# The opening of a two-layer cross-attention and feed-forward kernel: order of the first splits, where the second batch's queries and the last layer's keys are computed, and who issues the copies

## The chip, the core and the metric

One core of a Trainium2 chip, with its TensorE, VectorE, ScalarE, GpSimd and SyncE and the DMA queues that the last three issue to. The metric is the device time of one execution in microseconds; the median of three runs is shown.

## The reference

Four blocks follow each other, each added to x of shape (2, 512, 128), float32: a cross attention of 16 heads of width 8 over 154 context tokens with two masks, a self attention (causal) with a mixture of four expert networks, a second cross attention with 16 query heads and 4 key heads, and a mixture of eight experts with a shared one. What the change touches comes from the first and the third block:

```python
q = (query @ Wq.T + bq)...      # first block, query = layernorm(x)
k = (key @ Wk.T + bk)...        # key = value = ctx_1024, 154 tokens
att = q k^T / sqrt(d)
att = where(pad_mask == 0, -1e9, att); att = where(subsq_mask == 0, -1e9, att)
out = softmax(att) @ v
...
K = (k @ W_k)...                # third block: 4 key heads, the same context
```

## The kernel before

Every attention is cut into items of one batch and four heads: eight items in each of the three attentions. An item's score is computed twice. First, queries on the rows (`s_job`, L1015), of which VectorE takes the negative maxima (L1452); after four heads it splits them into three bfloat16 parts (`split_max`, L1463 to L1466), TensorE transposes them (`maxima`, L1053), ScalarE copies them to `nrows` (L770) and issues a small DMA which puts them into the query stack `QA` as extra rows (L773). Second, the transposed scores (`t_job`, from L1055), from which ScalarE takes the exponent (L760), and `pass_v` multiplies by the values.

Float32 queries and keys are held as three bfloat16 parts each. ScalarE writes the float32 result (`f32T`) and its high part (`hi_part`, L732), VectorE the other two (`split`, L1440 to L1442), and copies from SBUF to SBUF (`stack_dmas`, L431) place the parts in `QA`, `KS` or `K1` as a stack of 96 rows. Such a step has an index k: `SP_K0` the keys and `SP_Q0[0]`, `SP_Q0[1]` the queries of the two batches in the first attention, `SP_K1` the last attention's keys. Each has half 0 and half 1 (heads 0 to 7 and 8 to 15), nine copies a half. `by_pool` says which of the nine GpSimd issues; SyncE issues the others. For `SP_K0` and `SP_Q0[0]` it is half of them (for queries 5 of 9), for `SP_Q0[1]` and `SP_K1` none. SyncE's order is: loads, keys, first queries, four loads of late weights, rows of ones, second queries (L431, 18 copies), more rows of ones (L508), small loads, last keys.

The order of the work is written out by hand, the same for each engine: `run_slots` goes through numbered slots. A slot of an early item holds two score jobs, with the maximum of each on VectorE. Slots -7 to -4 hold the scores of item 0, slots -3 to 0 those of item 1, and the transposed scores of item 0 start at slot 0; an item takes four slots. Beside the slots run generators, each with a pair (first, until): it makes a step at the end of each slot from `first` on, and one in the middle of each slot between `first` and `until`, both excluded. The queries of a batch are `prep_cross0(b)`, with the same number of yields on each engine: statistics (VectorE), scale (ScalarE), normalising (VectorE, L1425), transposes (TensorE, L1002), copy to `yT` (ScalarE, L715), projection (TensorE, L1147), bias and high part (ScalarE, L793, L732), split (VectorE). Masks are transposed in steps at -5 (L1370, L1373) and copied by ScalarE (L968).

Before the slots, TensorE multiplies the context by the keys' weights of both layers (L1341, L1342), transposes and projects the first batch, computes the values (L1351 to L1356), and then does all of the second batch's queries (`run_all(second)`). VectorE makes the masks (L1699 to L1706) around the split of the first queries and normalises the second batch between. `START_QUERIES1` is (0, 0) and used by VectorE alone: its split of the second queries comes in slot 2. The score banks are 3, 4 and 7; bank 7 (`CTX_BANK`) first holds the last layer's keys, so the third score job waits for `f32_ready` of `SP_K1`.

Of the kernel before, what the change touches and what calls it, by code (L numbers as in the profile page):

```python
# [43 lines left out]
P = 128  # L44
B, S, D = 2, 512, 128
H, HD = 16, 8
KV = 4
SC = 154
# [27 lines left out]
SP_K0, SP_Q0, SP_K1, SP_SELF, SP_Q1 = 0, (1, 2), 3, 4, 8  # L76
# [59 lines left out]
SELF_START, CROSS1_START = 7, 1000  # L136


START_MASKS, START_QUERIES1, START_KEYS1, START_WEIGHTS = (-5, 0), (0, 0), (9, 0), (3, 0)
START_SELF = [(19, 32), (34, 48)]  # L140
START_FFN0 = (52 + SELF_START, 0)
START_HIDDEN = (4 * 2 * ITEMS + SELF_START, 0)
# [35 lines left out]
def run_slots(slots, attention_slot, between):  # L178


    for slot in slots:
        halves = attention_slot(slot)
        next(halves)
        for (first, halves_until), work in between:
            if first < slot < halves_until:
                next(work, None)
        run_all(halves)
        for (first, _), work in between:
            if slot >= first:
                next(work, None)  # L190


def run_all(work):
    for _ in work:
        pass


def build(nc, early, late, consts, vecs, bs1, ws2, b2, bs2, bv, rscale, pad_mask, sub_mask, x, out):
    with ExitStack() as ctx:
# [3 lines left out]
        def sem(name):  # L203
            return ctx.enter_context(nc.semaphore(name))
# [72 lines left out]
        def bank(b, rows=P, n=512, at=0):  # L277
            return PS[0:rows, b, at:at + n]
# [4 lines left out]
        def W(name, chunk=0, n=D):  # L283
            src, (at, size) = (we, EARLY[name]) if name in EARLY else (wl, LATE[name])
            n = min(n, size)
            return src[:, at + chunk * n:at + chunk * n + n]
# [5 lines left out]
        def V(name):  # L292
            i = VECS.index(name)
            return vec[:, i:i + 1]
# [12 lines left out]
        ctxT = we[:, 0:B * SC]  # L307
        T_BANKS, S_BANKS, PV_BANK = (0, 1), (3, 4, 7), 5
        SIDE = (2, 6)
        OUT_BANKS = (PV_BANK, SIDE[0])  # L310
        CTX_BANK = S_BANKS[2]


        in_x, in_early, in_const, in_vec, in_bv = sems("in_x", B), sem("in_early"), sem("in_const"), sem("in_vec"), sem("in_bv")
# [3 lines left out]
        pool_fills, fill_pieces = sem("pool_fills"), sem("fill_pieces")  # L318
        ones_ready = sem("ones_ready")
        stack_fill = sem("stack_fill")  # L320
        ctx_mm, ctx_v, rest1_ready = sem("ctx_mm"), sem("ctx_v"), sem("rest1_ready")
        mask_ready, maskt_mm, maskt_ready = sem("mask_ready"), sem("maskt_mm"), sem("maskt_ready")
        stacked = [sems(f"stacked_{half}", N_SPLITS) for half in range(2)]
        stacked_by_pool = [sems(f"stacked_by_pool_{half}", N_SPLITS) for half in range(2)]
# [73 lines left out]

        def by_pool(k, part, other):

            if k in (SP_Q0[1], SP_K1):
                return False
            if k >= SP_SELF:
                return part != other and (part, other) != (2, 0)
            return (part + other + on_q_side(k)) % 2 == 1
# [170 lines left out]
        def _(pool):  # L576
# [46 lines left out]
            def self_stacks(b):  # L623
                for group in self_copies(b, True):
                    for copies in group:
                        stack_dmas(pool, *copies)
# [10 lines left out]

            normed = [0]
            pool.wait_ge(pool_fills, fills[0])
            self_stacks(0)  # L640
            rows_of_self(0)
            pool.wait_ge(ctx_v, 1)
# [32 lines left out]
        def _(act):  # L675
# [97 lines left out]
                    nc.scalar.dma_start(QAv[STACK:TOP, b, 4 * g:4 * g + 4, :].rearrange("p h (t c) -> p (h t) c", c=P),  # L773
                                        nrows[:, M % 2, :]).then_inc(max_rows[M % 2], 16)

            def keys_of_context(k, done, src, rows, bias):
                act.wait_ge(ctx_mm, done)
                dst = f32T[0:rows, f32_slot(k), 0:B * SC]
                if bias is None:
                    nc.scalar.activation(dst, src, ACT.Copy).then_inc(f32_ready, 1)  # L780
                else:
                    nc.scalar.activation(dst, src, ACT.Identity, bias=bias).then_inc(f32_ready, 1)
                hi_part(k, rows, B * SC)
# [171 lines left out]
            first, second = prep_cross0(0), prep_cross0(1)  # L955
            for _ in range(2):
                next(first)
            keys_of_context(SP_K0, 1, bank(0, P, B * SC), P, V("x0_bk"))
            act.wait_ge(vec_scaled, 1)
            for _ in range(3):  # L960
                next(first)
            run_all(second)
            keys_of_context(SP_K1, 2, bank(CTX_BANK, KV * HD, B * SC), KV * HD, None)

            def masks():
                for b in range(B):
                    act.wait_ge(maskt_mm, b + 1)
                    nc.scalar.activation(msk_t[:, b, :], bank16(T_BANKS[b]), ACT.Copy).then_inc(maskt_ready, 1)  # L968
                    yield

            run_slots(FIRST_SLOTS, attention_slot, [(START_MASKS, masks()), (START_SELF[0], prep_self(0)), (START_SELF[1], prep_self(1)),
                                              (START_FFN0, ffn0_in(0))])
            run_ffn0(hidden, outputs, attention_slot, ffn0_in(1), prep_cross1(0))
            exp_table()
# [14 lines left out]
        def _(pe):  # L989
# [25 lines left out]
            def s_job(N, hh, k):  # L1015
                layer, b, g = place(N)
                h = 4 * g + hh
                if h % HALF == k == 0:
                    wait_stacked(pe, q_split(layer, b), h // HALF)
                    if layer == CROSS0 and b == 0:  # L1020
                        wait_stacked(pe, SP_K0, h // HALF)
                    if layer == SELF:
                        wait_stacked(pe, SP_SELF + 2 * b + 1, h // HALF)
                        pe.wait_ge(pool_fills, FILL_ALL)
                        pe.wait_ge(consts_cast, 2)
                    if layer == CROSS1:
                        wait_stacked(pe, SP_K1, 0)
                ts, w = s_jobs(layer)[k]
                sj = s_index(N, hh, k)
                bk = S_BANKS[sj % 3]  # L1030
                if S_BANKS[sj % 3] == CTX_BANK and sj < 3:
                    pe.wait_ge(f32_ready, SP_K1 + 1)
                if sj >= 3:
                    pe.wait_ge(s_max, sj - 2)
                for i, t in enumerate(ts):
                    q = QAv[0:STACK, b, h, P * t:P * t + P]
                    if layer == SELF:
                        keys = KSv[0:STACK, b, h, 0:w]
                    elif layer == CROSS0:
                        keys = K0[0:STACK, h, SC * b:SC * b + SC]  # L1040
                    else:
                        keys = K1[0:STACK, g, SC * b:SC * b + SC]
                    last = mm(bank(bk, P, w, w * i), q, keys, start=True, stop=layer == CROSS1)  # L1043
                    if layer == CROSS0:
                        last = mm(bank(bk, P, w, w * i), ident_b[:, :], msk[:, b, t, :], start=False, stop=True)  # L1045
                    if layer == SELF:
                        last = mm(bank(bk, P, P, P * t), ident_b[:, :], causal_b[:, :], start=False, stop=True)  # L1047
                last.then_inc(s_mm, 1)
# [290 lines left out]

            pe.wait_ge(in_early, 16)  # L1340
            mm(bank(0, P, B * SC), W("x0_k"), ctxT, start=True, stop=True).then_inc(ctx_mm, 1)  # L1341
            mm(bank(CTX_BANK, KV * HD, B * SC), W("x1_k"), ctxT, start=True, stop=True).then_inc(ctx_mm, 1)  # L1342
            pe.wait_ge(in_const, 16)
            first, second = prep_cross0(0), prep_cross0(1)
            for _ in range(5):
# [9 lines left out]
                    mm(PS[rows, PV_BANK, at0 + D:at0 + 2 * D], rest, W("x0_v"), start=True, stop=True)  # L1355
                    last = mm(PS[rows, T_BANKS[1], at1 + KV * HD:at1 + 2 * KV * HD], rest, W("x1_v"), start=True, stop=True)  # L1356
            last.then_inc(ctx_mm, 1)
            run_all(second)

            pe.wait_ge(consts_cast, 1)  # L1360
            pe.wait_ge(f32_ready, SP_K0 + 1)
# [2 lines left out]
            def masks():  # L1364
                for b in range(B):
                    pe.wait_ge(mask_ready, b + 1)
                    if b == 1:
                        pe.wait_ge(ctx_v, 1)
                    for t in range(TB):
                        tr(bank16(T_BANKS[b])[:, P * t:P * t + P], msk[:, b, t, 0:P], ident_b[:, :])  # L1370
                    for t in range(TB):
                        for i in range(4):
                            last = tr(bank16(T_BANKS[b])[KR * i:KR * i + KR, S + P * t:S + P * t + P], msk[:, b, t, CR:SC], ident_b[:, :])  # L1373
                    last.then_inc(maskt_mm, 1)
                    yield

            def first_hidden():
                for k in range(len(H_BANKS)):
                    hidden(0, k)
                    yield  # L1380

            run_slots(FIRST_SLOTS, attention_slot, [(START_MASKS, masks()), (START_SELF[0], prep_self(0)), (START_SELF[1], prep_self(1)),
                                                    (START_FFN0, ffn0_in(0)), (START_HIDDEN, first_hidden())])
            run_ffn0(hidden, outputs, attention_slot, ffn0_in(1), prep_cross1(0), ahead=len(H_BANKS))
            pe.wait_ge(y_used, NT)
# [19 lines left out]
        def _(dve):  # L1405
# [286 lines left out]
            for i in range(4):  # L1692
# [2 lines left out]
            link(nc.vector.memset(V1[:, :, :, HD], 1.0))  # L1695
            next(second)

            dve.wait_ge(in_mask, 32)
            nc.vector.tensor_scalar(sub_z, sub_i, 0.0, NEG, ALU.is_equal, ALU.mult)  # L1699
            link(nc.vector.tensor_scalar(pad_z, pad_i.rearrange("p (b k) -> p b k", b=B), 0.0, NEG, ALU.is_equal, ALU.mult))  # L1700
            nc.vector.tensor_tensor(msk[:, 0, :, :], sub_z, pad_z[:, 0, :].unsqueeze(1).to_broadcast([P, TB, SC]), ALU.min)\
                .then_inc(mask_ready, 1)
            run_all(first)
            for _ in range(2):
                next(second)
            nc.vector.tensor_tensor(msk[:, 1, :, :], sub_z, pad_z[:, 1, :].unsqueeze(1).to_broadcast([P, TB, SC]), ALU.min)\  # L1706
                .then_inc(mask_ready, 1)

            dve.wait_ge(ctx_mm, 3)
            dve.wait_ge(in_bv, 16)  # L1710
            bias = bv_b[:, :].rearrange("p (h d) -> p h d", d=HD)
            for b in range(B):
# [15 lines left out]
            last.then_inc(ctx_v, 1)  # L1728

            def keys1():  # L1730
                split(SP_K1, KV * HD, B * SC)
                yield
                nc.vector.tensor_copy(causal_b[:, :], C("causal"))
                nc.vector.tensor_copy(causal_tb[:, :], C("causal_t"))
                nc.vector.tensor_copy(spread_b[:, :], C("spread")[0:3 * E1, :]).then_inc(consts_cast, 1)
                yield
# [110 lines left out]
```

## Time and profile before

| | us |
|---|---|
| median of 3 runs | 379.64 (376.87 to 379.65) |
| the profiled execution | 372.18 |
| its span | 370.4 |
| TensorE busy (matmul) | 307.2 (83%) |
| VectorE busy | 217.7 (59%) |
| ScalarE busy | 195.6 (53%) |
| GpSimd busy | 82.3 (22%) |
| mean granted TensorE clock | 0.949 of 2.4 GHz |

The profiled execution is one of its own, shorter than the three others. The busy shares are means over stages; in the chain that ended last TensorE has 56%, VectorE 18%, ScalarE 11% and DMA 7%. The page's line of granted clock, in 40 slices of 9.26 us, starts 9, 8, 6, 9: TensorE is at half clock for part of the second and third slice.

### The profile page before, as it was taken

Reading aid. Unit: us, or ns where it says so; the run is one execution under the profiler, and the core shown is the slowest. Engines: PE = TensorE matmul, PEld = TensorE weight load, DVE = VectorE, ACT = ScalarE, POOL = GpSimd, SP = SyncE. Lnnn points to the kernel's source line nnn. Section 1 sums busy time; section 2 is a strip of 40 time slices with the busy share of each in tenths; the row PEclk is TensorE's granted clock in tenths of the full one; section 3 lists DMA queues with packets and bytes.
Section 4 is the critical chain, followed back from the end, with each engine's and each line's share of the span. In section 5 each row is a group of like instructions: output and inputs, shape, how many; then the busy total and the mean of one; then the engine's idle time right before and its main releaser. Section 6 shows DMA issues by size and latency. Waiting matters only on the chain.

```text
span 370.4 us, 6103 instructions
## 1 busy us (share of the span) xinstructions
PE 307.2 (83%) x2146; PEld 165.7 (45%) x2172; DVE 217.7 (59%) x691; ACT 195.6 (53%) x423; POOL 82.3 (22%) x149
## 2 busy tenths in 40 slices
PE   4487999898659799999878877998986889888986
PEld 1365545443225444554443233483483344443645
DVE  5967776745495977777755113006147777852653
ACT  3243544487115756666467538358553565557450
POOL 7896000007800490000100001050641600000000
PEclk9869999999868999999999999999995799999999
DMA  7492310003600270000000000000310310000001
GB/s 223 129 300 94 86 41 19 5 0 102 158 0 1 74 170 19 3 1 3 2 1 5 0 2 0 0 2 0 90 37 4 96 38 3 3 1 0 3 0 57
DMA packets 15823, 16.44 MB, mean 44 GB/s; under 512 B 5093, under 2 KB 13842, under 8 KB 15794
## 3 DMA queue, kind: packets, MB, share of 16 engines
q1 hardware_dynamic: 10826, 10.84, 9.7%
q0 software_dynamic: 3744, 4.93, 5.6%
q10 hardware_dynamic: 1224, 0.30, 0.4%
q8 instruction: 17, 0.28, 0.3%
q14 instruction: 12, 0.10, 0.1%
HBM read 4.78 MB, written 0.52 MB: 14 GB/s over the span
## 4 chain that ended last, share of the span: by engine, by line
PE 56%; DVE 18%; ACT 11%; DMA 7%; issue 5%; ACTq 1%; SPq 1%; POOL 0%; DVEq 0%; POOLq 0%
PE PS L1107 8%; PE PS L1043 8%; DMA QA<-nrows 5%; DVE nmax L1452 5%; PE PS L1239 5%; PE PS L1257 4%; PE PS L1096 3%; PE PS L1071 3%; ACT PR L760 3%; PE PS L1002 2%; PE PS L1118 2%; PE PS L1235 2%; PE PS L1314 2%; PE PS L1045 2%; PE PS L1076 2%
## 5 line engine op out<-in xcount | busy, mean ns | idle before, releaser
L1452 DVE TENSOR_REDUCE nmax<-PS 128x2 f32<-128x308 f32 (+4 forms) x256 | 112.9, 478 | 59.4 <-PE PS L1047 26.1
L760 ACT ACTIVATE PR<-PS 128x512 f32<-128x512 f32 x208 | 96.1, 498 | 58.3 <-PE PS L1072 28.3
L1043 PE MATMUL PS<-KS,QA 96*128 96x154 bf16 (+4 forms) x256 | 64.6, 284 | 11.9 <-DVE nmax L1452 7.9
L431 POOL DMA_DIRECT2D QA<-parts x50 | 28.5, 576 | 100.1 <-ACT parts L732 97.9
L1043 PEld LDWEIGHTS PS<-KS,QA 96*128 96x128 bf16 x256 | 26.0, 102 | 47.1 <-DVE nmax L1452 29.6
L1071 PE MATMUL PS<-QA,KS 128*128 128x384 bf16 (+3 forms) x116 | 33.3, 292 | 6.3 <-ACT PR L760 4.6
L1047 PE MATMUL PS<-causal_b,ident_b 128*128 128x128 bf16 x128 | 29.7, 233 | 0.0
L1072 PE MATMUL PS<-causal_tb,ident_b 128*128 128x128 bf16 x128 | 27.7, 218 | 2.2 <-ACT PR L760 1.7
L1107 PE MATMUL PS<-PR,VS 128*9 128x512 f32 (+3 forms) x256 | 23.2, 435 | 1.4 <-ACT O L746 1.4
L1045 PE MATMUL PS<-msk,ident_b 128*128 128x154 bf16 x128 | 23.9, 242 | 0.0
L1474 DVE RECIPROCAL rden<-PS 128x16 f32<-128x16 f32 x24 | 6.2, 256 | 29.0 <-PE PS L1118 29.0
L1043 PE MATMUL PS<-K,QA 96*128 96x154 bf16 x128 | 19.3, 252 | 4.6 <-DVE nmax L1452 3.2
L746 ACT ACTIVATE O<-PS 128x512 f32<-128x512 f32 x24 | 14.3, 595 | 15.1 <-PE PS L1107 14.9
L1071 PEld LDWEIGHTS PS<-QA,KS 128*128 128x128 bf16 x128 | 12.5, 97 | 21.6 <-ACT PR L760 13.6
L653 POOL TENSOR_TENSOR X<-X,Y 128x512 f32<-128x512 f32 x2 | 2.5, 1272 | 82.1 <-DVE Y L1564 82.1
L903 ACT ACTIVATE PR<-PS 128x512 f32<-128x512 f32 x26 | 15.0, 598 | 10.9 <-PE PS L1239 9.5
L1235 PE MATMUL PS<-yT,wl 128*128 128x512 f32 x36 | 17.6, 608 | 2.3 <-ACT PR L903 2.3
L1416 DVE BATCH_NORM_STATS2 stats<-X 128x6 f32<-128x128 f32 x32 | 7.0, 281 | 20.3 <-POOL X L664 18.4
L1239 PE MATMUL PS<-PR,wl 128*128 128x512 f32 x40 | 18.5, 597 | 0.5 <-ACT PR L903 0.5
L1096 PE MATMUL PS<-PR,VR 128*128 128x512 f32 x32 | 17.9, 643 | 0.6 <-ACT PR L760 0.6
L1043 PEld LDWEIGHTS PS<-K,QA 96*128 96x128 bf16 x128 | 11.1, 106 | 16.0 <-DVE nmax L1452 9.8
L1107 PE MATMUL PS<-PR,V 128*9 128x512 f32 x128 | 17.3, 614 | 0.0
(198 smaller groups left out, 518.5 us busy)
## 6 DMA issues: line engine op xcount, KB each, us to landing
QA<-parts SPq DMA_DIRECT2D x58, 64.0 KB
QA<-parts POOLq DMA_DIRECT2D x50, 64.0 KB, 3.1
wl<-in_late SPq DMA_DIRECT2D x4, 665.5 KB, 6.7
KS<-parts POOLq DMA_DIRECT2D x20, 64.0 KB, 3.0
KS<-parts SPq DMA_DIRECT2D x16, 64.0 KB
cst<-in_consts SPq DMA_DIRECT2D x1, 552.0 KB, 4.9
X<-in_x SPq DMA_DIRECT2D x2, 256.0 KB, 4.5
KS<-parts SPq DMA_DIRECT2D x10, 38.5 KB
```

What stands on the lines that cost most here:

```text
L431: e.dma_start(dst(at), src(part)).then_inc((stacked_by_pool if pool_side else stacked)[half][k], 16)
L760: nc.scalar.activation(PRv[0:rows, N % 2, head, at:at + S - q0], bank(T_BANKS[tj % 2], rows, S - q0, q0), ACT.Exp).then_inc(probs, 1)
L1043: last = mm(bank(bk, P, w, w * i), q, keys, start=True, stop=layer == CROSS1)
L1045: last = mm(bank(bk, P, w, w * i), ident_b[:, :], msk[:, b, t, :], start=False, stop=True)
L1047: last = mm(bank(bk, P, P, P * t), ident_b[:, :], causal_b[:, :], start=False, stop=True)
L1071: mm(bank(bk, P, S - q0, q0), KSv[:, b, h, P * j:P * j + P], QAv[:, b, h, q0:S], start=True, stop=False)
L1072: last = mm(bank(bk, P, P, q0), ident_b[:, :], causal_tb[:, :], start=False, stop=True)
L1096: mm(bank(PV_BANK), VR[:, b, g, :], PRv[:, N % 2, 0, REST_AT:REST_AT + S], start=True, stop=False)
L1107: last = mm(PS[32 * head:32 * head + HD + 1, PV_BANK, q0:S], v, PRv[0:rows, N % 2, head, at:at + S - q0], start=layer == SELF and j == 0, ...
L1235: last = mm(bank(bk), W(w, chunks[0]), yT[:, tokens(b)], start=True, stop=True)
L1239: last = mm(bank(bk), W(w, chunks[i]), HB[:, s, :], start=i == 0, stop=i == len(srcs) - 1)
L1452: nc.vector.tensor_reduce(nmax[:, N % 2, at:at + len(ts)], PS[:, S_BANKS[sj % 3], 0:w * len(ts)].rearrange("p (t k) -> p t k", k=w), AX.X, ...
```

## The change

- VectorE runs `run_all(first)`, with the split of `SP_Q0[0]`, before it waits for the masks; both masks follow back to back.
- `second = prep_cross0(1)` makes one step before the slots on each engine and then runs as a generator with START_QUERIES1 = (-7, 0), listed ahead of the masks.
- The last layer's keys are multiplied by TensorE and copied by ScalarE in `keys1` at slot 9, in side bank 6, with a semaphore of their own (`k1_mm`); VectorE's `keys1` yields once first. `CTX_BANK` and its wait in `s_job` go.
- `by_pool` gives GpSimd 5 of each 9 copies of `SP_Q0[1]`; GpSimd issues them after its last fill, ahead of the self layer's.

```diff
-START_MASKS, START_QUERIES1, START_KEYS1, START_WEIGHTS = (-5, 0), (0, 0), (9, 0), (3, 0)
+START_MASKS, START_QUERIES1, START_KEYS1, START_WEIGHTS = (-5, 0), (-7, 0), (9, 0), (3, 0)
...
-            if k in (SP_Q0[1], SP_K1):
+            if k == SP_K1:
                 return False
...
             pool.wait_ge(pool_fills, fills[0])
+            for half in range(2):
+                stack_dmas(pool, SP_Q0[1], half, range(3), True)
             self_stacks(0)
...
-            run_all(second)
-            keys_of_context(SP_K1, 2, bank(CTX_BANK, KV * HD, B * SC), KV * HD, None)
+            next(second)
+
+            def keys1():
+                act.wait_ge(k1_mm, 1)
+                keys_of_context(SP_K1, bank(SIDE[1], KV * HD, B * SC), KV * HD, None)
+                yield
...
-                if S_BANKS[sj % 3] == CTX_BANK and sj < 3:
-                    pe.wait_ge(f32_ready, SP_K1 + 1)
...
-            mm(bank(CTX_BANK, KV * HD, B * SC), W("x1_k"), ctxT, start=True, stop=True).then_inc(ctx_mm, 1)
...
-            run_all(second)
+            next(second)
+
+            def keys1():
+                bk = side(1, f32_ready, SP_K1 + 1)
+                mm(bank(bk, KV * HD, B * SC), W("x1_k"), ctxT, start=True, stop=True).then_inc(k1_mm, 1)
+                yield
...
-            run_slots(FIRST_SLOTS, attention_slot, [(START_MASKS, masks()), (START_SELF[0], prep_self(0)), (START_SELF[1], prep_self(1)),
+            run_slots(FIRST_SLOTS, attention_slot, [(START_QUERIES1, second), (START_MASKS, masks()), (START_KEYS1, keys1()),
+                                                    (START_SELF[0], prep_self(0)), (START_SELF[1], prep_self(1)),
...
+            run_all(first)
             dve.wait_ge(in_mask, 32)
...
-            run_all(first)
-            for _ in range(2):
-                next(second)
             nc.vector.tensor_tensor(msk[:, 1, :, :], sub_z, pad_z[:, 1, :].unsqueeze(1).to_broadcast([P, TB, SC]), ALU.min)\
                 .then_inc(mask_ready, 1)
...
             def keys1():
+                yield
                 split(SP_K1, KV * HD, B * SC)
```

## Rows read from the trace of the kernel before

**Rows 1.** Chain that ended last, opening: start us, us, engine and work.
```profile
14.94 1.12 DVE Y L1425 x4
16.11 1.13 PE PS L1002 x4
...
17.91 2.09 PE PS L1147 x2
20.02 0.70 ACT f32T L793
20.89 0.29 PE PS L1043
...
28.41 0.28 ACT nrows L770
28.71 2.68 DMA QA<-nrows
...
31.67 0.38 PE PS L1083
...
48.03 4.88 DMA QA<-nrows
```

**Rows 2.** Timeline of VectorE: start us, us, engine, line, operation, tiles, count, idle before.
```profile
10.49 0.87 DVE L1416 BATCH_NORM_STATS2 stats<-X 128x6 f32<-128x128 f32 x4
...
13.16 0.68 DVE L1440 TENSOR_TENSOR res<-f32T,parts 128x512 f32<-128x512 f32 x1
...
14.34 0.69 DVE L1442 TENSOR_TENSOR parts<-res,parts 128x512 bf16<-128x512 f32 x1
...
20.04 0.12 DVE L1727 MEMSET VR<- 6x72 f32 x1
21.59 3.04 DVE L1452 TENSOR_REDUCE nmax<-PS 128x2 f32<-128x308 f32 x6 [1.44 <-PE PS L1045]
...
27.28 0.17 DVE L1463 TENSOR_TENSOR nparts<-nmax 128x16 bf16<-128x16 f32 x1
...
27.91 0.18 DVE L1466 TENSOR_TENSOR nparts<-nres,nparts 128x16 bf16<-128x16 f32 x1
...
35.48 0.68 DVE L1440 TENSOR_TENSOR res<-f32T,parts 128x512 f32<-128x512 f32 x1
```

**Rows 3.** Timelines of GpSimd and SyncE, the two that issue the copies.
```profile
15.32 4.48 POOL L431 DMA_DIRECT2D QA<-parts  x8 [1.39 <-DVE parts L1442]
...
33.76 0.52 POOL L580 MEMSET tail<- 1x512 f32 x1
...
14.12 5.49 SPq L431 DMA_DIRECT2D QA<-parts  x8
...
47.22 1.53 SPq L508 DMA_DIRECT2D KS<-ones_b  x2
```

**Rows 4.** Tile QA, 0 to 60 us: time from issue to landing.
```profile
DMA to landing us min/median/max: 2.4/3.0/4.7
```

**Rows 5.** Timelines of TensorE and ScalarE.
```profile
6.12 1.23 PE L1342 MATMUL PS<-we 128*32 128x308 f32 x2
...
9.14 1.12 PE L1147 MATMUL PS<-yT,we 128*128 128x512 f32 x2 [0.75 <-ACT yT L715]
...
11.80 0.26 PE L1356 MATMUL PS<-we 128*32 128x32 f32 x8
...
37.80 0.24 PE L1043 MATMUL PS<-KS,QA 96*128 96x154 bf16 x1 [0.40 <-DVE nmax L1452]
...
52.95 0.39 PE L1076 MATMUL PS<-QA,KS 128*128 128x512 bf16 x1 [0.74 <-DMA QA<-nrows]
...
20.74 0.63 ACT L732 ACTIVATE parts<-f32T 128x512 bf16<-128x512 f32 x1
```

**Rows 6.** Windows: busy us of each engine, granted clock, DMA share, GB/s.
```profile
18.00:21.00 3.00, 2.10 (x4) 0.55 (x5) 1.88 (x15) 0.95 (x2) 2.88 (x7) 0.50 0.73 173
...
24.00:27.00 3.00, 3.00 (x56) 2.40 (x55) 1.31 (x4) 1.62 (x2) 2.65 (x6) 0.71 1.03 424
```

More of the change, by code:

```diff
@@ L310, in build @@
         OUT_BANKS = (PV_BANK, SIDE[0])
-        CTX_BANK = S_BANKS[2]
         in_x, in_early, in_const, in_vec, in_bv = sems("in_x", B), sem("in_early"), sem("in_const"), sem("in_vec"), sem("in_bv")
@@ L320, in build @@
         stack_fill = sem("stack_fill")
-        ctx_mm, ctx_v, rest1_ready = sem("ctx_mm"), sem("ctx_v"), sem("rest1_ready")
+        ctx_mm, k1_mm, ctx_v, rest1_ready = sem("ctx_mm"), sem("k1_mm"), sem("ctx_v"), sem("rest1_ready")
         mask_ready, maskt_mm, maskt_ready = sem("mask_ready"), sem("maskt_mm"), sem("maskt_ready")
@@ L774, in attention_slot, with keys_of_context @@
                                         nrows[:, M % 2, :]).then_inc(max_rows[M % 2], 16)
-            def keys_of_context(k, done, src, rows, bias):
-                act.wait_ge(ctx_mm, done)
+            def keys_of_context(k, src, rows, bias):
                 dst = f32T[0:rows, f32_slot(k), 0:B * SC]
@@ L957, in _ @@
                 next(first)
-            keys_of_context(SP_K0, 1, bank(0, P, B * SC), P, V("x0_bk"))
+            act.wait_ge(ctx_mm, 1)
+            keys_of_context(SP_K0, bank(0, P, B * SC), P, V("x0_bk"))
             act.wait_ge(vec_scaled, 1)
@@ L1380, in first_hidden @@
                     yield
-            run_slots(FIRST_SLOTS, attention_slot, [(START_MASKS, masks()), (START_SELF[0], prep_self(0)), (START_SELF[1], prep_self(1)),
+            run_slots(FIRST_SLOTS, attention_slot, [(START_QUERIES1, second), (START_MASKS, masks()), (START_KEYS1, keys1()),
+                                                    (START_SELF[0], prep_self(0)), (START_SELF[1], prep_self(1)),
                                                     (START_FFN0, ffn0_in(0)), (START_HIDDEN, first_hidden())])
@@ L1702, in _ @@
                 .then_inc(mask_ready, 1)
-            run_all(first)
-            for _ in range(2):
-                next(second)
             nc.vector.tensor_tensor(msk[:, 1, :, :], sub_z, pad_z[:, 1, :].unsqueeze(1).to_broadcast([P, TB, SC]), ALU.min)\
                 .then_inc(mask_ready, 1)
-            dve.wait_ge(ctx_mm, 3)
+            dve.wait_ge(ctx_mm, 2)
             dve.wait_ge(in_bv, 16)
```

## The prediction

> **What bounds the kernel now.** I read the chain of waits first, then each engine's timeline up to 50 us, then the two queues that issue the copies. The profiled execution took 372.18 us for a span of 370.4 us, so 1.8 us lie around the span. Nearly all of the 370 us is a hand-made order of slots on TensorE, VectorE and ScalarE; the change touches its first 50 us. Within them one point sets everything later: T0, the first transposed score bank of slot 0, at 31.67 us [rows 1]. From there slot follows slot, and no later step is tied to the clock on the wall, so what moves T0 moves the end.
>
> T0 hangs on a short chain: the first score matmul at 20.89, the eighth score job and its maximum, the split of the first item's maxima on VectorE (it ends at 28.09), TensorE's transpose, ScalarE's copy at 28.41, and the 2.68 us of the small copy of rows [rows 1, 2]. From first score to T0 is 10.8 us.
>
> What releases the first score at 20.89? The chain names ScalarE's f32T at 20.02 and, through it, the second batch's projection at 17.91 [rows 1]. I do not believe it. TensorE is through with that projection when ScalarE starts to read it at 20.02; the first score job waits for no later value of it (the wait for f32_ready at K1 guards only the third job). It does wait for half 0 of the first batch's query copies. SyncE issues eight of these from 14.12; the split that the second one needs is seen at 15.32, as the GpSimd row shows, so SyncE waited 0.59 us after its first one, and each costs (5.49 - 0.59)/8 = 0.61 us [rows 3]. Half 0 is its first four; the fourth starts at 15.32 + 2 x 0.61 = 16.54. The first score comes 4.35 us later, within the 2.4 to 4.7 us in which such copies land [rows 4]. I take the copies as the gate, with the projection close behind.
>
> **The change part by part.**
>
> *Queries split ahead of the masks.* VectorE ends the statistics at 11.8 us (10.49 + 0.87, and 0.4 for the aggregates) and now goes straight to the split, which runs from first instruction to last 13.16 to 15.03, 1.87 us [rows 2]. It will end at 13.7 instead of 15.03. GpSimd gains the whole 1.3 us, since it sat idle for 1.39 ahead of its last eight copies [rows 3]; three of them, 0.56 each, belong to half 0, which is out by 15.7. SyncE reaches its first query copy at 14.12 whatever VectorE does, because ten key copies are ahead, so it gains only its wait of 0.59. Half 0's last copy starts at 14.12 + 3 x 0.61 = 15.95; plus 4.35, the first score at 20.3. Gain 0.6. VectorE's value work, which ended at 20.16, ends 1.1 earlier without the normalising (1.12, rows 1) and covers nothing then.
>
> *The second batch's queries between the slots.* Their generator starts after slot -7 and, since its pair is (-7, 0), makes two steps in every slot from -6 on: in the middle and at the end. Counting the yields: VectorE normalises between its third and fourth maximum; TensorE transposes after its fourth score job and projects in the middle of slot -5, after the fifth; ScalarE copies, adds the bias and takes the high part; and VectorE's **split of the second queries comes at the end of slot -5, ahead of maxima seven and eight**, without which T0 cannot be. Before, this split stood at 35.48, past T0, and TensorE lost 0.40 us on it [rows 2, 5]. Now step by step, with first score 20.3: VectorE's first maximum 0.7 later, at 21.0 (20.89 to 21.59), three of them at 3.04/6 = 0.51 each, to 22.5 [rows 2]; normalising 1.12, 23.6; transposes 1.13 and ScalarE's copy of 0.6 (16.11 to the projection's start at 17.91 is 1.8), so the projection starts at 25.45; its result is ready 2.11 later, 27.56; bias 0.70 and high part 0.63, 28.9; split 1.87, 30.85; maxima seven and eight 0.9, 31.75; split of the maxima 0.81 (27.28 to 28.09), 32.55; from there to the row copy 0.62 (28.09 to 28.71), to its landing 2.68, and 0.28 to the matmul: T0 at 36.1 [rows 1, 2, 5]. The score jobs in between, the mask transposes and ScalarE's two mask copies lie beside this chain. The row copy's issue has less traffic around it than at 28.7, so I take 0.3 off: 35.8, that is **+4.2 us**.
>
> *At which clock?* TensorE stood idle from 12.07 to 16.11 and was at a granted clock of 0.50 from 18 to 21 us, though it was busy 2.10 of these 3 us [rows 1, 5, 6]. Now it stands idle longer, until 20.3, works for 2 us, waits 1.3 for the normalised rows, so I price transposes and projection at 1.2 GHz. At 2.4 GHz the projection costs 1.12 instead of 2.09 [rows 1, 5] and the transposes half: 1.6 us less, the lower bound. The Trainium skill (TensorE: Matmul & The Clock Gate, Part 1) says that half clock is the default state and activity releases it, and that the count of slow matmuls differs from run to run; by it alone the projection might run at full clock and the sum be 1.6 us smaller. The row for 18 to 21 us speaks for the slow one.
>
> *What leaves slots 0 to 2.* The second split (1.87 us of VectorE) goes: TensorE gets back its 0.40 and little more, since VectorE is idle elsewhere there; between 0 and 1.9, I take **-0.5**.
>
> *Last layer's keys at slot 9.* The matmul leaves the opening at 6.12, where nothing waited for it, and enters TensorE's full stretch behind slot 9. Its price lies between 0.67 (1.12 x 308/512 columns) and the 1.23 of its row [rows 5]. It takes side bank 6, so it also waits for ScalarE's copy of the maxima, about 0.35 (0.28 and the way to it). ScalarE's two copies and VectorE's split, one slot later, lie beside it, and so does SyncE's copying: nobody needs these keys before the last layer. I take **+1.0**, bounds 0 and 1.6.
>
> *Half of the second queries' copies on GpSimd.* It has nothing from its last fill at 33.8 [rows 3] until the self layer; ten issues of 0.56 fit. The copies are needed at slot 9, some 46 us, and arrive before that either way: nothing. But SyncE, with 8 copies instead of 18, sends the rows of ones about 11 us earlier than 47.22. Those stood beside the row copy of 48.03, which took 4.88 us and cost TensorE 0.74 of idle time before 52.95 [rows 1, 3, 5]. This goes; the ones now fall at about 36 to 39, near item 1's row copy, which has about 2.4 us of room. **-0.8**, bounds -0.9 and +0.5.
>
> Sum: 4.2 - 0.5 + 1.0 - 0.8 = **+3.9 us**. The profiled time becomes 376.1. The median of the runs shown is 379.64, 7.5 above the profiled one; the same 3.9 on it give **383.5 us**. Against no change, about 1% (3.8 us) can be told, so my forecast lies right at that bound.
>
> **Rivals.**
>
> *The first score starts much earlier (not slower in the measurement).* If the copies' 4.35 us were traffic and they land after the shortest 2.4 [rows 4], the first score is at 18.35, VectorE, free at 19.05, starts 1.9 sooner, and TensorE, at work earlier, has its clock back by the projection (before, at 0.71 on the mean of 24 to 27, it came back there, some 5 us after the first score [rows 6]; now at about 23.2, against a projection at 23.5): 1.1 less. 3.9 - 3.0 = +0.9, 380.5 us. It decides once half 0 is there before about 18.5. For it: the chain blames the projection, not the copies. Against: 16.54 to 20.89 fits landing under load, and the load stays. The Trainium skill (DMA: Bandwidth & Descriptors, Anatomy of one DMA) gives a copy about 2.0 us of fixed cost; an estimate by it puts the first score at 18.0, near this rival; the row's median of 3.0 is already above it.
>
> *Low clock past T0.* With holes in TensorE's work from 28 to 36 the granted clock could stay at 0.50 into slot 0. The work of 3 us would take up to 1.6 more: +5.5, 385.1. For: 0.50 was kept at 2.10 of 3 us busy. Against: from the projection on, TensorE has jobs and mask transposes without a hole for some 5 us.
>
> *The change does not bring the copies forward.* Should SyncE's engines and not its issue limit half 0, the first score stays at 20.9: +4.5, 384.1.
>
> *Faster.* By over 1% would take 7.7 us off the sum; no row has that. Only if VectorE's second split were not ahead of maximum seven (-3.3) and the first score early (-1.9) and the clock high.
>
> **How the numbers follow.** The likeliest case, 3.9 with its bounds (high clock -1.6; keys, ones and split +1.3), 0.60: 381.5 to 385.5. Early first score 0.18; low clock 0.11; no earlier copies 0.06; faster, or nothing at all, 0.05. Over 1% slower (above 383.4): a little over half of the first (0.33), all of low clock and of no earlier copies (0.17): 0.50. Faster by over 1%: 0.05. Within 1%: the rest of the first and the early first score, 0.27 + 0.18 = 0.45. The range 379.0 to 387.0 leaves out the last case and the worst of low clock.
>
> **What would show it.** In the profile after: first score at 20.3; VectorE's split of the high part (L1440 for 512 columns) between maxima six and seven at about 29; T0 near 36; the projection at 2.1 us; PEclk 0.50 reaching to 28 or so; no wait before the fourth row copy. I am wrong if maximum seven comes before the second split, if the first score starts before 19, or if the distance from T0 to the end changes by over 2 us, which would mean that later slots depend on something I took as fixed.

## The result

The changed kernel takes 382.93 us (median of 4 runs, 379.99 to 384.44) against 378.25 for the kernel before beside it (4 runs, 375.20 to 379.65); the ratio is 1.0198, with a 95% interval of 1.0131 to 1.0265. The ratio counts only the faster executions of each kernel, those within some 1.5% of its fastest, so it need not be that of the medians: these differ by 4.7 us, while 2.0% of 378 is some 7.5 us. The forecast was 383.5 us, from 379.0 to 387.0, with slower by over 1% at 0.50. The time lies where it was said, and the direction too, but by the ratio the loss is about twice the 3.9 us of the sum. Single executions of the kernel before spread over some 11 us, of the changed kernel over 5.5, so differences below are read from profiles step by step, and from ratios only with their interval.

The profiled execution has a span of 380.5 us, 10.1 over the one before. All but 0.5 of it has arisen by item 3's maxima, at 50 us. The starts of TensorE's transposes of the items' maxima show it (one every four slots). Items are counted from one here and below: item 2 is the second, item 1 of the slots.

| | first score | T0 | item 2 | item 3 | item 4 | item 5 | span |
|---|---|---|---|---|---|---|---|
| before | 20.89 | 31.67 | 33.73 | 40.17 | 47.45 | 55.65 | 370.4 |
| after | 20.48 | 36.81 | 39.64 | 49.75 | 57.02 | 65.51 | 380.5 |
| difference | -0.4 | +5.1 | +5.9 | +9.6 | +9.6 | +9.9 | +10.1 |

T0 is 5.1 later, 3.7 more are lost between items 2 and 3, and then the distance hardly moves to the end. The chain of waits of the changed kernel, first part (start, us, engine and work), stands against [rows 1]:

```profile
9.76 2.09 PE PS L1151 x2
...
16.48 3.70 DMA QA<-parts
20.18 0.31 issue
20.48 0.29 PE PS L1047
...
22.73 1.34 DVE Y L1434 x4
24.12 1.13 PE PS L1008 x4
25.27 0.61 ACT yT L716
25.92 2.09 PE PS L1151 x2
28.03 0.70 ACT f32T L793
28.75 0.64 ACT parts L733
29.41 0.70 DVE res L1449
...
31.29 0.78 DVE nmax L1461 x2
...
33.53 2.83 DMA QA<-nrows
36.36 0.45 issue
36.81 0.63 PE PS L1087
...
40.22 5.12 DMA QA<-nrows
45.38 0.39 PE PS L1080
```

The first score now hangs on a copy of the first queries that SyncE issued at 16.48, and from there every step of the second queries' chain stands in the path, in the predicted order: normalising, transposes, projection, high part, split, maxima seven and eight, row copy. VectorE's timeline has the split where it was expected, between maxima six and seven, with VectorE idle for 0.39 us ahead of it; it stands against [rows 2]:

```profile
13.25 0.69 DVE L1449 TENSOR_TENSOR res<-f32T,parts 128x512 f32<-128x512 f32 x1 [1.59 <-ACT parts L733]
...
28.55 0.48 DVE L1461 TENSOR_REDUCE nmax<-PS 128x2 f32<-128x308 f32 x1 [2.28 <-PE PS L1049]
29.41 0.69 DVE L1449 TENSOR_TENSOR res<-f32T,parts 128x512 f32<-128x512 f32 x1 [0.39 <-ACT parts L733]
...
31.21 0.86 DVE L1461 TENSOR_REDUCE nmax<-PS 128x2 f32<-128x308 f32 x2
```

What the forecast did not have is the second half of the loss. TensorE's timeline at item 2's first transposed scores, and at the keys' matmul behind slot 9, whose 0.70 us and wait of 0.36 are what was priced:

```profile
45.38 0.39 PE L1080 MATMUL PS<-QA,KS 128*128 128x512 bf16 x1 [2.50 <-DMA QA<-nrows]
57.62 0.70 PE L1365 MATMUL PS<-we 128*32 128x308 f32 x2 [0.36 <-ACT nrows L771]
```

SyncE's queue in the same stretch ([rows 3] has it before):

```profile
31.44 5.26 SPq L430 DMA_DIRECT2D QA<-parts  x8
36.74 1.53 SPq L507 DMA_DIRECT2D KS<-ones_b  x2
38.31 2.70 SPq L507 DMA_DIRECT2D K<-ones_b  x1
41.06 2.44 SPq L534 DMA_DIRECT2D w_tail<-in_ws  x1
```

The rows of ones go out 10 us earlier, at 36.74. SyncE is still issuing them at 40.22 when ScalarE issues item 2's row copy, a load of weights (`w_tail`) follows at 41.06, and the row copy takes 5.12 us, so TensorE waits 2.50. In windows of the same kernel (busy us of each engine; then granted clock, DMA share, GB/s):

```profile
24.00:27.00 3.00, 2.71 (x10) 1.82 (x11) 0.92 (x3) 0.60 (x1) 2.71 (x5) 1.00 1.02 417
...
36.00:39.00 3.00, 2.19 (x11) 1.61 (x13) 0.90 (x4) 0.60 (x1) 3.00 (x6) 0.51 0.57 167
39.00:42.00 3.00, 3.00 (x30) 2.07 (x28) 2.49 (x8) 1.71 (x4) 1.43 (x3) 0.93 0.56 121
42.00:45.00 3.00, 0.88 (x9) 0.35 (x5) 0.95 (x2) 0.91 (x2) 0.00 (x0) 1.00 0.19 43
45.00:48.00 3.00, 2.40 (x16) 1.84 (x18) 1.56 (x6) 1.05 (x2) 0.00 (x0) 0.71 0.05 6
48.00:51.00 3.00, 3.00 (x15) 1.06 (x14) 0.96 (x2) 0.41 (x2) 0.00 (x0) 0.72 0.00 0
```

TensorE is busy 0.88 of 3 us while it waits for that copy, and right behind the granted clock is at half for part of two windows (0.71 and 0.72): the way from item 2 to item 3 is 3.7 us longer than before, for a wait of 2.50. At T0 it was at half clock as well (0.51).

### The profile page after: what moved, and what is told of

Same layout as the page of the kernel before. It is cut to its first block, busy times and chain, and to the rows that moved or that the text cites. A ratio compares the mean times of both kernels' runs of the same rounds, so it can differ in the third digit from the quotient of the medians.

```text
span 380.5 us, 6104 instructions
## 1 busy us (share of the span) xinstructions
PE 311.7 (82%) x2146; PEld 168.8 (44%) x2172; DVE 218.9 (58%) x691; ACT 195.2 (51%) x423; POOL 88.0 (23%) x159
## 4 chain that ended last, share of the span: by engine, by line
PE 56%; DVE 16%; ACT 11%; DMA 9%; issue 4%; SPq 1%; ACTq 1%; POOL 0%; DVEq 0%; POOLq 0%
PE PS L1111 8%; PE PS L1047 7%; DMA QA<-nrows 5%; PE PS L1243 4%; DVE nmax L1461 4%; PE PS L1261 4%; PE PS L1100 3%; PE PS L1075 3%; ACT PR L761 3%; PE PS L1008 3%; PE PS L1122 2%; PE PS L1087 2%; PE PS L1239 2%; PE PS L1080 2%; PE PS L1318 2%
## 5 line engine op out<-in xcount | busy, mean ns | idle before, releaser
L1047 PE MATMUL PS<-KS,QA 96*128 96x154 bf16 (+4 forms) x256 | 65.4, 287 | 16.6 <-DVE nmax L1461 8.5
L430 POOL DMA_DIRECT2D QA<-parts x60 | 34.0, 573 | 104.3 <-ACT parts L733 102.4
L1049 PE MATMUL PS<-msk,ident_b 128*128 128x154 bf16 x128 | 24.8, 247 | 0.0
L1100 PE MATMUL PS<-PR,VR 128*128 128x512 f32 x32 | 18.7, 668 | 0.6 <-ACT PR L761 0.6
L1047 PEld LDWEIGHTS PS<-K,QA 96*128 96x128 bf16 x128 | 11.0, 105 | 16.4 <-DVE nmax L1461 10.1
L1087 PE MATMUL PS<-msk_t,ident_b 128*128 128x512 bf16 x39 | 15.6, 400 | 2.4 <-DMA QA<-nrows 1.8
```

What stands on the lines that cost most here:

```text
L430: e.dma_start(dst(at), src(part)).then_inc((stacked_by_pool if pool_side else stacked)[half][k], 16)
L1100: mm(bank(PV_BANK), VR[:, b, g, :], PRv[:, N % 2, 0, REST_AT:REST_AT + S], start=True, stop=False)
```

## The experiments

All ratios are to the kernel before in the same job. For each kernel its first score, T0, the way from item 2's to item 3's transposes, and the ratio:

| kernel | first score | T0 | item 2 to 3 | ratio (95%) |
|---|---|---|---|---|
| before | 20.89 | 31.67 | 6.44 | 1 |
| before again (e7) | 20.68 | 32.10 | 7.42 | 0.9994 (0.9936 to 1.0053) |
| changed | 20.48 | 36.81 | 10.1 | 1.0198 (1.0131 to 1.0265) |
| changed again (e8) | 20.73 | 36.73 | 11.1 | 1.0175 (1.0096 to 1.0254) |
| changed, second split late (e1) | 20.62 | 35.23 | 6.45 | 1.0019 (0.9973 to 1.0064) |
| changed, queries from slot 0 (e2) | 20.93 | 32.03 | 7.75 | 1.0017 (0.9976 to 1.0058) |
| changed, extra matmul (e3) | 21.08 | 37.02 | 11.9 | 1.0287 (1.0237 to 1.0337) |
| changed, SyncE copies all (e4) | 20.43 | 37.34 | 6.9 | 1.0115 (1.0071 to 1.0160) |
| changed, ones held back (e9) | 20.21 | 35.98 | 6.2 | 1.0061 (1.0020 to 1.0102) |
| changed, queries in the opening (e10) | 21.35 | 32.03 | 6.44 | 0.9976 (0.9937 to 1.0016) |
| before, keys at slot 9 (e11) | 20.59 | 32.01 | 6.45 | 1.0025 (0.9980 to 1.0070) |
| before, split first (e5) | 20.90 | 32.94 | 6.44 | 0.9899 (0.9816 to 0.9983) |
| before, GpSimd's half (e6) | 20.32 | 31.83 | 6.45 | 0.9905 (0.9855 to 0.9955) |
| before, both (e12) | 21.73 | 33.47 | 6.44 | 0.9896 (0.9847 to 0.9946) |

**e1, the split alone put back behind T0.**

```diff
                 yield
+                for _ in range(11 if b else 0):
+                    yield
                 split(SP_Q0[b])
```

> The changed kernel, but VectorE's split of the second batch's queries waits for the end of slot 2, as in the kernel before. Theory 1 (the split ahead of maxima seven and eight is on the path to T0): maximum seven starts right after maximum six, about 29.1 instead of 31.2, and T0 comes 1.9 us earlier than in the changed kernel, near 34.9 instead of 36.8. Rival (T0 waits for ScalarE's mask copies and a slow TensorE anyway): T0 stays within 0.5 us of 36.8. Of the whole time both expect the gain at T0 and no more, unless the later copies move SyncE's rows of ones.

Measured: maximum seven starts at 29.66 instead of 31.21, T0 at 35.23, 1.6 earlier. VectorE's timeline:

```profile
28.57 0.48 DVE L1461 TENSOR_REDUCE nmax<-PS 128x2 f32<-128x308 f32 x1 [2.28 <-PE PS L1049]
29.66 0.48 DVE L1461 TENSOR_REDUCE nmax<-PS 128x2 f32<-128x308 f32 x1 [0.62 <-PE PS L1049]
30.60 0.48 DVE L1461 TENSOR_REDUCE nmax<-PS 128x2 f32<-128x308 f32 x1 [0.46 <-PE PS L1049]
```

The split was on the path, a little below its 1.87, since the eighth score job then came only for 30.60. But the ratio falls by 1.8 points, more than T0 explains. It is weak evidence, since the ten executions spread from 374.79 to 385.89 us and their median, 379.95, is 1.2% above that of before. SyncE's copies wait for the split, so the rows of ones moved too, to 46.05, away from item 2's row copy. Two causes in one edit; e4 and e9 part them.

**e2, the whole of the second queries behind T0.**

```diff
-START_MASKS, START_QUERIES1, START_KEYS1, START_WEIGHTS = (-5, 0), (-7, 0), (9, 0), (3, 0)
+START_MASKS, START_QUERIES1, START_KEYS1, START_WEIGHTS = (-5, 0), (0, 0), (9, 0), (3, 0)
```

> The changed kernel with START_QUERIES1 = (0, 0): the second batch's queries run on all engines one step a slot from slot 0 on, behind T0. Theory 1 (their chain between the first slots is what costs): from the first score (20.5) to T0 it takes the 10.8 us of the kernel before again, T0 at 31.3, and the time is 4 to 6 us below the changed kernel, at or a little below the kernel before. Rival (the opening is bound by the copies of the first queries and the clock, and the work only changes its place): T0 at 34 or later, time within 2 us of the changed kernel. A second risk is that the copies for slot 9 come too late: then the fifth item's scores wait and most of the gain is lost there.

T0 is at 32.03, 11.1 behind the first score: theory 1 for T0. The time is that of before, some 7 us under the changed kernel, where 4 to 6 were expected. It is not lower, and TensorE's timeline shows where the work went:

```profile
35.89 0.66 PE L1008 MATMUL PS<-cst,Y 128*128 128x128 f32 x4 [0.47 <-DVE Y L1434]
38.02 1.02 PE L1151 MATMUL PS<-yT,we 128*128 128x512 f32 x2
...
43.62 0.24 PE L1047 MATMUL PS<-KS,QA 96*128 96x154 bf16 x1 [0.72 <-DVE nmax L1461]
48.87 0.24 PE L1047 MATMUL PS<-KS,QA 96*128 96x154 bf16 x1 [0.67 <-DMA QA<-parts]
```

Transposes and projection now stand in TensorE's full slots, and the copies for slot 9 come 0.67 us too late, the second risk named.

**e3, the removed matmul added again, its result unread.**

```diff
+            mm(bank(S_BANKS[2], KV * HD, B * SC), W("x1_k"), ctxT, start=True, stop=True)
```

> The changed kernel plus one more matmul in the opening, the last layer's keys into score bank 7, whose result nobody reads: TensorE has the same work at 6 us as in the kernel before. Theory 1 (the removed matmul kept TensorE's granted clock up, and without it the first projection took 2.09 us instead of 1.12): the first projection is back at about 1.1 us, the high part of the first queries 1 us earlier, the first score at about 19.9, and T0 near 36. Rival (the constants arrived 0.6 us later in this one execution and the rest is chance): the projection stays at 2.1 us in this kernel too.

The first projection stays at 2.07, T0 is at 37.02, item 2's row copy takes 6.14 us. Theory 1 falls: the matmul does not bring the clock back. e7 says the same from the other side. The ratio of 1.0287 lies over that of the changed kernel; its early weights landed at 5.50 against 4.68, and why the rest is slower I did not settle.

**e4, SyncE issues all copies of the second queries.**

```diff
-            if k == SP_K1:
+            if k in (SP_Q0[1], SP_K1):
                 return False
...
-            for half in range(2):
-                stack_dmas(pool, SP_Q0[1], half, range(3), True)
```

> The changed kernel with all 18 copies of the second queries issued by SyncE, none by GpSimd. Theory 1 (handing half of them to GpSimd lets SyncE send its rows of ones beside the second item's row copy, which then took 5.12 us instead of some 2.4): that row copy lands in about 2.5 us, no wait of 2 us or more at slot 4, and the rows of ones stand beside the fourth item's row copy instead, at a cost of about 0.7; the time is 3 to 4 us below the changed kernel. Rival (the row copy is slow for GpSimd's copies beside it, or for any copies): it stays at 4 us or more and the time is that of the changed kernel within 1 us.

The rows of ones leave at 42.61, and nothing waits for item 2's row copy: from item 2 to item 3 it is 6.9 us instead of 10.1. The ratio drops by 0.8 points, about 3 us. T0 stays late at 37.34, and there the granted clock is at half through two windows; windows of this kernel, columns as above:

```profile
36.00:39.00 3.00, 2.06 (x11) 1.46 (x12) 0.47 (x1) 0.60 (x1) 0.00 (x0) 0.50 0.38 104
39.00:42.00 3.00, 3.00 (x15) 1.60 (x13) 2.05 (x8) 0.87 (x2) 0.00 (x0) 0.50 0.35 98
42.00:45.00 3.00, 3.00 (x28) 2.05 (x27) 1.69 (x4) 1.79 (x3) 0.00 (x0) 0.87 0.29 72
```

**e9, GpSimd's half kept, the rows of ones held back.** This leaves the copies of the queries as changed and takes only the meeting away. The new wait also holds back what SyncE issues behind the rows of ones, the load of `w_tail` first.

```diff
             sp.wait_ge(pool_fills, FILL_KS1)
+            sp.wait_ge(max_rows[1], 16)
             ones_rows(KS[STACK:TOP, 0:K0_AT], H, S)
```

> The changed kernel with one wait more on SyncE: the rows of ones of the self layer go out only when the second item's row copy has landed. Theory 1 (these DMAs, issued beside that row copy, stretch it from 2.5 to between 5 and 6 us): the second item's row copy lands in 2.3 to 2.8 us, TensorE no longer waits 2.5 to 3.5 us for it at slot 4 nor loses its clock there, and the time is 3 to 5 us below the changed kernel, a ratio of 1.005 to 1.010 to before. T0 stays at 36.7. Rival (the row copy is slow for the load of the second queries' copies ahead of it): it still takes over 4 us, ratio above 1.013.

Chain of waits of this kernel, then TensorE, then SyncE and GpSimd:

```profile
38.62 2.84 DMA QA<-nrows
```

```profile
41.50 0.39 PE L1081 MATMUL PS<-QA,KS 128*128 128x512 bf16 x1 [0.22 <-DMA QA<-nrows]
```

```profile
31.01 5.26 SPq L430 DMA_DIRECT2D QA<-parts  x8
41.52 1.53 SPq L507 DMA_DIRECT2D KS<-ones_b  x2
```

```profile
34.55 5.57 POOL L430 DMA_DIRECT2D QA<-parts  x10 [0.30 <-POOL tail L580]
```

SyncE's copies of the queries stand just ahead of the row copy and GpSimd's beside it, as in the changed kernel, yet the row copy takes 2.84 us and TensorE waits 0.22. The ratio is 1.0061 instead of 1.0198 (1.0175 in e8): 1.1 to 1.4 points, some 4 to 5 us (3 by the medians of e9 and e8), and from item 2 to item 3 it is 6.2 us instead of 10.1 and 11.1. So what made the row copy slow is what SyncE issues behind its copies of the queries, the rows of ones and the load of `w_tail`; the queries' copies as they lie here are not enough. Which of the two weighs more was not parted. In e1, e10 and e12 a row copy of 4.3 to 4.6 us had landed before `w_tail`'s load was issued, so the load is not needed for a slow copy; whether it adds to the 5.1 to 6.2 us is open.

**e7 and e8, both kernels once more.**

> The kernel before once more, for a second profile of it. Theory 1 (the first profiled execution of 372.18 us was a lucky one, as its first projection ran at full clock): this one shows a first projection of 2.1 us and a time of 374 to 378. Rival (the last layer's keys matmul ahead of it reliably brings the full clock): the first projection takes 1.1 us again.

> The changed kernel once more, on the same chip as the three others. Theory 1: T0 again 4 to 5 us later than in the kernel before of this job, the second item's row copy again over 4.5 us with a wait of some 2.5 us at slot 4, and half clock around it; ratio to before 1.013 to 1.027. Rival (the row copy's 5.12 us was chance): it lands in about 2.5 us, and the ratio is near 1.010.

The kernel before now has its first projection at 2.07 us (start 10.05) and T0 at 32.10; it has half clock past T0 as well (0.50 from 33 to 36 us), so this is not the change's. The profiles of the changed kernel and of all eleven other experiments had 2.07 to 2.09 too. The 1.12 in [rows 5], and part of the low 372.18 us, were of that one execution. Item 3's transpose comes 7.4 us later in e8 than in e7, but the spans differ by only 0.9 (382.4 and 381.5): what lies behind item 3 varies by more than the loss, and the 10.1 us between the first two profiles are no measure of it. The changed kernel repeats; its chain of waits, then TensorE's timeline:

```profile
33.85 2.60 DMA QA<-nrows
...
39.37 6.16 DMA QA<-nrows
```

```profile
20.73 0.29 PE L1047 MATMUL PS<-KS,QA 96*128 96x154 bf16 x1 [6.04 <-DMA QA<-parts]
...
45.57 0.60 PE L1080 MATMUL PS<-QA,KS 128*128 128x512 bf16 x1 [3.54 <-DMA QA<-nrows]
```

The wait at slot 4 is no chance. Half clock, though, comes this time only behind it, not at T0: the clock differs from execution to execution, the wait does not.

**e10, the second queries back in the opening, the other three parts as changed.**

```diff
-            next(second)
+            run_all(second)
```
(on TensorE and ScalarE; on VectorE its two steps between the masks, and with START_QUERIES1 = (0, 0) the rest from slot 0)

> The changed kernel with the second queries' normalising, transposes, projection and high part ahead of the slots again, and their split in slot 2; the split of the first queries ahead of the masks, the keys at slot 9 and GpSimd's half of the copies stay as changed. Theory 1 (of the four parts only the move of the second queries between the first slots costs, since that work lay in TensorE's wait for the copies): T0 at 31 to 32.5, ratio to before 0.985 to 0.995, so 8 to 11 us below the changed kernel. Rival (the keys at slot 9 and GpSimd's copies carry a good part of the loss): ratio at or above 1.003.

T0 at 32.03, ratio 0.9976: 2.2 points under the changed kernel. The move of the second queries is the loss, both its halves, the split ahead of the maxima and the early rows of ones that go with it (here at 45.09). The ratio missed the expected range by 0.3 points at its upper end: the rest of the change is worth less than I gave it. One reason stands in its chain of waits and in SyncE's timeline:

```profile
41.85 4.38 DMA QA<-nrows
```

```profile
45.09 1.53 SPq L507 DMA_DIRECT2D KS<-ones_b  x2
```

Item 3's row copy takes 4.38 us, and TensorE waits 0.47 for it. The rows of ones go out only 3.24 us behind its issue, when the quick row copies have landed; what stood beside it before that were copies of the queries issued by SyncE and GpSimd at the same time. So the rows of ones are not the only work that slows a row copy.

**e11, the keys at slot 9 alone**, on the kernel before:

```diff
-            mm(bank(CTX_BANK, KV * HD, B * SC), W("x1_k"), ctxT, start=True, stop=True).then_inc(ctx_mm, 1)
...
+            def keys1():
+                bk = side(1, f32_ready, SP_K1 + 1)
+                mm(bank(bk, KV * HD, B * SC), W("x1_k"), ctxT, start=True, stop=True).then_inc(k1_mm, 1)
+                yield
```
(with ScalarE's and VectorE's `keys1` as in the change, and without the third job's wait)

> The kernel before with one part of the change alone: the last layer's keys at slot 9. Theory 1: the matmul of 0.7 us and its wait of 0.36 for ScalarE's copy of the maxima stand in TensorE's full stretch, beside a wait of 0.7 for the fourth row copy that they partly fill; the third score job no longer waits for ScalarE. Time 0 to 1 us above before, ratio 0.999 to 1.004. Rival (the matmul in the opening is needed to keep TensorE's clock up): T0 1 us later or more, ratio above 1.004.

TensorE's timeline:

```profile
49.15 0.71 PE L1363 MATMUL PS<-we 128*32 128x308 f32 x2 [0.36 <-ACT nrows L770]
```

0.71 and a wait of 0.36, as priced; the ratio is 1.0025, with an interval that holds 1, since from item 4 to item 5 it takes 8.48 us instead of 8.20: the matmul fills most of a wait that was there. T0 does not move, against the rival.

**e5, e6 and e12, the parts that cost nothing.** Split ahead of the masks alone:

```diff
+            run_all(first)
             dve.wait_ge(in_mask, 32)
...
-            run_all(first)
             for _ in range(2):
                 next(second)
```

> The kernel before with one part of the change: VectorE splits the first queries ahead of the masks; the second batch's queries stay ahead of the slots, normalised between the two masks. Theory 1 (the copies of the first queries release the first score, and TensorE's and ScalarE's work on the second queries fits into that wait): the first score comes 0.3 to 0.6 us earlier than in the kernel before where the second projection is done by then, T0 the same, time within 1 us of before. Rival (the second projection is the gate, as the chain of the profile had it): the split pushes the second normalising back by some 1.9 us less the mask's 1.5, the first score does not move or comes later.

GpSimd's half alone (e4's diff the other way round, on the kernel before), and both:

> The kernel before with one other part of the change alone: GpSimd issues half of the second queries' copies. Theory 1 (what this part does is to move SyncE's rows of ones; it hurts only where they meet a row copy that TensorE needs soon): the rows of ones go out at 42 to 46 instead of 47.2, between the row copies of the third and fourth item (40.8 and 48.0), the wait of 0.74 at 52.95 goes or shrinks, the time is 0 to 1 us below before. Rival (GpSimd's copies load the queues beside the row copies in any case): one of the two row copies takes over 4 us and the time is 1 us or more above before.

> The kernel before with the two parts that helped when alone: the first queries split ahead of the masks and GpSimd issuing half of the second queries' copies. Theory 1: their gains lie in different places (the first copies; the fourth row copy) and add up in part: ratio 0.980 to 0.990. Rival (both only take effect through the same row copy, or the first one's gain was chance, since its T0 came later): ratio about 0.990, that of GpSimd's half alone.

In e5 the second projection starts 1.1 later, 19.04, and with it the keys' copy that guards the third score job, so T0 moved back to 32.94; TensorE's timeline of e5:

```profile
19.04 2.07 PE L1147 MATMUL PS<-yT,we 128*128 128x512 f32 x2 [0.69 <-ACT yT L715]
22.86 0.31 PE L1043 MATMUL PS<-KS,QA 96*128 96x154 bf16 x1 [0.72 <-ACT f32T L780]
```

Its gain of 1% has no step in the profile that bears it, and e12 is not faster than e6: the rival of e12 holds, the split first brings nothing here. GpSimd's half brings some: in e6 the rows of ones go out at 44.34, between two row copies, and from item 4's transposes to item 5's it takes 7.28 us (48.67 to 55.95) instead of 8.20. From item 3 to item 4 it loses 0.2 again (7.49 instead of 7.28). That is 0.7 us of the 3.6 that the ratio says; the rest is not explained. e6 at 0.9905 and e12 at 0.9896 beat both kernels; e6 needs the fewest edits.

## Why the prediction was right or wrong

- *The first queries' copies release the first score*: shown. The chain after, and TensorE's row in e8, name DMA QA<-parts. Predicted 20.3, measured 20.48 (20.73 in e8). The way there was not the predicted one: the split ended at 15.13, not 13.7, since the first projection took 2.07 us, and VectorE sat idle 1.59 for ScalarE's high part. The last copy went out at 16.48, not 15.95, and landed sooner than I had it (3.70 us and 0.31 behind it, against 4.35); two errors nearly cancel. With both kernels at 2.07 the split starts 0.5 us earlier (13.00 in e8, 13.54 in e7), not 1.3, and the gain of 0.6 at the first score did not arise (20.73 and 20.68).
- *The early first score*, a rival with 0.18: it did not come. SyncE's copy took 3.70 us to land, not 2.4. The 2.0 us of the Trainium skill (DMA: Bandwidth & Descriptors, Anatomy of one DMA), from which the prediction estimated 18.0, stand there for copies that GpSimd issues.
- *Chain to T0*: shown in order and, step by step, in size. From the first score to T0 it was 16.3 us against the 15.5 I had: normalising 1.34 instead of 1.12, and the row copy 2.83 with 0.45 behind it, where I had taken 0.3 off. e1 prices the split at 1.6 of my 1.87. (The steps add up to 4.1, not 4.2, and the bounds named around 3.9 give 381.9 to 384.8, not 381.5 to 385.5; neither changes the forecast.)
- *Slow clock in the projection*: right by its length, 2.09 us, where the same matmuls take 1.02 in e2 at 38.02. The sign that I named, a granted clock of 0.50 up to 28, did not show: the view has 1.00 for 24 to 27 in the changed kernel and in e8, and 0.50 from 24 to 30 in e9, though the projection takes 2.07 to 2.09 in all three. So for these stretches the half clock rests on the lengths. The Trainium skill (TensorE: Matmul & The Clock Gate, Part 1) has half clock as the default and slow matmuls that vary from run to run; the first projection's 2.07 us in all profiles but one, which has 1.12, agree with it.
- *Low clock past T0*, a rival with 0.11: it came in the profiled execution and in e4, and did not in e8, e1 and e9. It cost some 0.8 us from T0 to item 2 (2.83 instead of 2.07 in e8). It is not bound to the change, as it came in the kernel before too (e7).
- *Second split out of slot 2 (-0.5)*: about half of it, 0.28 us. From item 2 to item 3 it takes 6.16 us in e9, with 0.22 of waiting in it, and 6.44 to 6.45 in the kernels before and in e1, e10 and e11, which have the split there, where the clock is full.
- *Keys at slot 9 (+1.0)*: the work as priced (0.70 + 0.36). By its place it stands where TensorE waited 0.74 for the fourth row copy, between item 4 and item 5, so that both together change little (8.49 us from item 4 to item 5 instead of 8.20), as +1.0 and -0.8 had it.
- *SyncE's rows of ones (-0.8)*: **the step that failed**. I saw them move to 36 to 39 beside item 2's row copy and gave this copy 2.4 us of room, as if 4.9 us were its worst. It took 5.12 and 6.16 us, TensorE waited 2.50 and 3.54, and a slow stretch followed. e9 puts the price at 1.1 to 1.4 points, some 4 to 5 us, instead of a gain of 0.8. Its bound of +0.5 was too narrow. The arithmetic of when they would be issued was right, what the meeting does to the row copy was mis-sized, and the gain behind item 4 (0.9, as e6 shows) was real but far smaller than the loss.
- *The sign of being wrong*: I had said that a distance from T0 to the end changed by over 2 us would mean that later slots depend on something I took as fixed. It grew by 5.0 us between the two profiles (338.7 to 343.7). One pair of profiles alone does not show it, as e7 has 349.4, but the 3.7 to 4.7 us from item 2 to item 3 do: the later slots depend on when SyncE's other DMAs go out.
- So a forecast of +3.9 met +7.5 by the ratio (+4.7 by the medians; in e8 +6.6 and +6.1): T0 nearly right, item 2 some 4 to 5 us wrong. That 382.93 lies so near to 383.5 is luck: the median of before shown first, 379.64, was above the 378.25 and 375.5 to 376.4 of later ones, and this excess made up for the missing loss.

## What to carry to other kernels

Work that stands in front of a wait for a transfer was free here; moved behind it, it became a chain across three engines whose hops add up, and T0 came 4.6 to 5.1 us later. So look for what the engine idles for before giving it less to do. Where a generator is stepped twice a slot, count its yields on every engine to see which step comes ahead of the instruction that the next item needs. A queue that gets shorter sends all that is behind it earlier: look at what small, urgent transfer it then meets.

## What the runs showed of the hardware

ScalarE's row copy of 12 KB landed in 2.4 to 2.9 us in the quick cases and in 2.7 to 3.8 us for item 1 in two profiles of the kernel before (2.68 and 3.79). It took 4.3 to 6.2 us in nine profiles, and in each SyncE issued its DMAs with rows of ones (7 to 48 KB) before it had landed, though the DMA engines' mean share was as low as 0.19 in one window. Copies of 64 KB beside it do not do this where GpSimd alone issues them at the time (e9, 2.84 us) and cost TensorE no wait where SyncE alone does (e4); where both did (e10, 4.38 us), the row copy had been under way for 3.24 us before the first row of ones went out. Which property of the small DMAs makes it so was not tried. The same kernel's executions spread from 372 to 383 us (before, 29 runs in one job), and its profiles differ in where the granted clock is at half, also far behind the opening.
